# Gated linear attention with a routed feed-forward layer on one core: attention output computed transposed, routing by compares, more resident expert weights

## Chip, cores and metric

The kernel runs on one core of a Trainium2 chip. The metric is the device time of one execution in microseconds; three runs of the kernel before are given. Everything is float32.

## What is computed

The input is 2 x 512 tokens of 256 numbers, kept as eight tiles of 128 tokens. First comes gated linear attention with 16 heads of 16 and chunks of 64 tokens:

```python
q, k, v = heads(x @ Wq), heads(x @ Wk), heads(x @ Wv)
gk = heads(log_sigmoid(x @ Wg1 @ Wg2 + bg2) / 16)
...
    o_inter = einsum('bhld,bhdv->bhlv', Q * scale * exp(G), S)
    A = where(tril, einsum('bhld,bhsd->bhls', Qh, Kh), 0.0)
    o_intra = einsum('bhls,bhsv->bhlv', A, V)
    S = S * exp(glast) + einsum('bhld,bhlv->bhdv', Ks, V)
o = o * rsqrt(mean(o * o over the 16 of a head) + EPS) * norm_w
o = (o * silu(x @ Wgate)) @ Wo
x1 = layernorm(x + o)
```

Then a mixture of experts on x1: scores are the softmax of `x1 @ gate_w.T` over 64 experts; each token takes its best 6; each expert holds at most 64 tokens, in the order of their numbers, and what comes later is dropped. An expert is `(silu(g) * u) @ down` with 96 hidden units; the result is weighted by the score. A shared expert of 192 units sees every token. The output is the layernorm of x1 plus the routed and the shared part.

## The kernel before, in words

The five engines each run an instruction stream written out by hand, with semaphores between them; nothing is reordered, so the order in each `tile_step`, `pair_step` and `shared_step` is the order on the engine. PE is the matmul engine, ACT is ScalarE, DVE is VectorE, POOL is GpSimd, SP issues most DMAs.

**Tile steps.** `tile_step(i)` works on several tiles at once: state product, attention and gate of tile i, projections of tile i+1 (and part of i+2), output projection, residual and layernorm of tile i-1, routing of tile i-2. On PE a step begins with `state(i)`, eight small products into `PX`. In the answers these names stand for: `QK` the PSUM bank with q and k (and with K transposed by `t_k`, copied back by ACT's `ev_k` into `w_r`); `VO` the bank with the values and then the attention output; `tA` the output transposed (`t_o`) and projected (`out_proj`); `tB` the gate and the decay; `SC` the scores; `X7` (shown as `X`) x1 transposed and the router's logits; `PX` the state and the routing count. ACT's `soft`, `ev_v` and `decays` make the decay's logarithm, lay the values out (`Vbd`, `Vz`) and make the exponentials `EQ` and `EK`; `spread_q` lays Q out for the scores; `gate_in` squares the attention output. DVE masks the scores (`causal`), keeps the state (`queried_state`, `closing_state`) and does the routing.

The attention of a tile has the masked scores as stationary operand and the values as moving one:

```python
mm(OG[c * C:(c + 1) * C, u * 32:(u + 1) * 32], Am[:, 2 * g + c, j, :],
   Vbd[par][:, 8 * c + u, :], u == 0, False)
```

**Routing.** `top8` and `max_index` give a token's experts; a one-hot array of 128 x 6 x 64 (`oh`) is made, summed to `sel`, PE counts with a triangle of ones how many earlier tokens chose each expert, and the count is picked out through the one-hot array again (`pm`, `pos`). GpSimd's `dispatch` then writes each token's row to its six slots in HBM, one indirect DMA per choice (`slot_rows<-rows,slot_u`). Before, the slot table is filled with empty rows (`slot_rows<-filler`), and the table of results with zeros; GpSimd issues that second fill in `fill_choice_rows`, between the coefficients (`fc`) of tile 1 and of tile 2.

**Pairs.** Two experts make a pair of 128 slot rows. SP loads the slot rows of a pair into one of six buffers (`gx`, seen as `late`), `pair_step` transposes them, multiplies, applies silu, multiplies again, and GpSimd scatters the results (`choice_rows<-soft,dest`); one buffer of results is free again when its scatter has landed (`d_put`). Pairs 4 to 27 run in a loop of twelve bodies, the others are written out. Of the 32 pairs' weights (640 KB each) pairs 0 to 13 are loaded during the tile steps, pairs 27 to 31 after the last attention, and pairs 14 to 26 are streamed into freed places while pairs run (`weight_place`).

**Shared expert and end.** The shared part of tiles 0 to 4 (`EARLY`) runs before the pairs, under the scatters, that of tiles 5 to 7 (`LATE`) after them. At the end the six result rows of a token are loaded, summed in halves on DVE (`halves`) and by identity matmuls on PE, and normalised.

## Time and profile before

| | us |
|---|---|
| median of 3 runs | 235.09 |
| lowest, highest | 232.78, 235.18 |
| the profiled execution: time | 236.81 |
| the profiled execution: span in the profile | 235.0 |
| PE busy in the span | 210.6 (90%) |
| DVE, ACT, GpSimd busy | 149.2, 130.1, 93.0 |

The span is what the profile covers; the execution's time has 1.8 us around it. Rows of the timeline give start and duration of an instruction or of a run of like ones; on PE a matmul in float32 leaves two records, and the last one's duration includes its way through the array, so the cost of a group is read from its start to the next group's start. Square brackets at a row's end give idle time of the engine before it and what ended it. PEclk 1.00 is the full 2.4 GHz, 0.50 is 1.2 GHz.

### The profile page before, as it was taken

To read this page: it belongs to the slowest core of one execution; us is meant where nothing else is said; L and a number is where in the kernel's file an instruction comes from. 1 tells how busy PE (TensorE), PEld (TensorE's weight loads), DVE (VectorE), ACT (ScalarE), POOL (GpSimd) and SP (SyncE) were. 2 spreads that over 40 slices of the span, in tenths; PEclk is the share of its full clock that TensorE was granted. 3 is DMA by queue.
4 is the path that set the end of the run, shared out by engine and by line. 5 is a ranking of instruction groups with operands and counts; after the bars stand their busy time and mean duration, and the time that the engine had idled before them with its cause. 6 is when DMAs were issued, how large, how long until landed. Compare 5 with 4: busy or idle time off the path is not lost.

```text
span 235.0 us, 5417 instructions
## 1 busy us (share of the span) xinstructions
PE 210.6 (90%) x1712; PEld 158.1 (67%) x1712; DVE 149.2 (63%) x594; ACT 130.1 (55%) x395; POOL 93.0 (40%) x120
## 2 busy tenths in 40 slices
PE   2989999979999999989665997999999999897993
PEld 1857878857878788877544974555655565595772
DVE  0138584597989898989856332465555655425894
ACT  2476687767979798784536012465555655412221
POOL 8100001603727272736577740254446545510000
PEclk9999999999999999999997796799999999997999
DMA  5999999999995728211890005369999992149961
GB/s 175 350 363 227 233 172 306 417 397 420 366 369 217 251 98 262 99 54 65 294 374 18 6 3 168 80 174 323 406 404 411 406 373 82 68 151 417 419 242 67
DMA packets 22905, 57.17 MB, mean 243 GB/s; under 512 B 3557, under 2 KB 13531, under 8 KB 22754
## 3 DMA queue, kind: packets, MB, share of 16 engines
q1 hardware_dynamic: 17922, 41.89, 54.0%
q0 software_dynamic: 4960, 14.99, 16.7%
q8 instruction: 12, 0.20, 0.4%
q14 instruction: 11, 0.09, 0.1%
HBM read 36.35 MB, written 22.76 MB: 252 GB/s over the span
## 4 chain that ended last, share of the span: by engine, by line
PE 47%; DMA 17%; DVE 13%; POOL 8%; issue 6%; ACT 5%; SPq 3%; DVEq 0%; POOLq 0%
DMA slot_rows<-filler 13%; PE VO L448 10%; PE QK L448 9%; POOL slot_rows L417 6%; PE SC L448 5%; PE tB L448 4%; PE PX L448 4%; SPq L308 3%; PE X L448 3%; DVE x1T_all L1196 3%; DMA choice_rows<-soft,dest 3%; PE tB L689 2%; PE tA L689 2%; PE tA L448 2%; POOL choice_rows L398 2%
## 5 line engine op out<-in xcount | busy, mean ns | idle before, releaser
L417 POOL DMA_INDIRECT slot_rows<-rows,slot_u x48 | 48.1, 1002 | 38.4 <-ACT rows L736 23.9
L439 POOL DMA_INDIRECT choice_rows<-soft,dest x32 | 31.1, 971 | 37.1 <-DVE dest L1188 20.5
L448 PEld LDWEIGHTS QK<-xT,w_r 128*128 128x128 f32 x128 | 17.0, 209 | 0.8 <-issue 0.4
L448 PE MATMUL QK<-xT,w_r 128*128 128x128 f32 x128 | 17.5, 295 | 0.0
L448 PE MATMUL SC<-w_r,Kbd 128*128 128x256 f32 x64 | 15.3, 381 | 2.0 <-issue 1.1
L448 PE MATMUL QK<-w_r,Sst 128*64 128x192 f32 x128 | 14.9, 357 | 0.0
L448 PE MATMUL VO<-w_r 128*64 128x32 f32 x256 | 14.8, 224 | 0.0
L448 PEld LDWEIGHTS VO<-w_r 128*64 128x64 f32 x256 | 13.9, 138 | 1.2 <-issue 0.3
L448 PEld LDWEIGHTS SC<-w_r,Kbd 128*128 128x128 f32 x64 | 12.0, 190 | 3.9 <-issue 2.4
L448 PE MATMUL VO<-w_r,Sst 128*64 128x192 f32 x128 | 14.6, 351 | 0.0
L736 ACT ACTIVATE w_r<-Qh 32x256 f32<-32x256 f32 x32 | 13.1, 411 | 1.7 <-DVE Qh L1036 1.4
L968 DVE COPY_PREDICATED w_r<-cst,SC 128x1024 f32<-128x1024 int32 x8 | 10.4, 1304 | 4.8 <-PE SC L448 4.4
L448 PE MATMUL VO<-w_r,xT 128*64 128x256 f32 (+1 forms) x128 | 13.1, 347 | 0.0
L1020 DVE SCALAR_TENSOR_TENSOR soft<-tB,soft 128x512 f32<-128x512 f32 x8 | 5.5, 690 | 11.1 <-ACT soft L781 10.6
L409 POOL TENSOR_TENSOR fc<-fa,fb 128x2 f32<-128x2 f32 x16 | 3.3, 234 | 22.8 <-ACT fb L803 22.8
L736 ACT ACTIVATE w_r<-VO 64x256 f32<-64x256 f32 x32 | 12.0, 374 | 0.3
L1175 DVE TENSOR_TENSOR Sst<-Sst,QK 128x96 f32<-128x96 f32 x16 | 4.1, 254 | 12.3 <-ACT Sst L921 12.3
L448 PE MATMUL PX<-w_r,Sst 96*64 96x256 f32 x64 | 10.4, 403 | 0.7 <-DVE Sst L1171 0.7
L448 PEld LDWEIGHTS VO<-w_r,xT 128*64 128x64 f32 x128 | 9.2, 142 | 2.4 <-issue 0.4
L935 ACT ACTIVATE vf_ln<-mvf,cst 128x1 f32<-128x1 f32 x8 | 2.4, 294 | 15.3 <-DVE mvf L1203 15.3
L448 PEld LDWEIGHTS QK<-w_r,Sst 128*64 128x64 f32 x128 | 8.5, 145 | 3.3 <-issue 1.4
L448 PE MATMUL tB<-wg,xT 128*128 128x256 f32 x32 | 10.0, 439 | 0.7 <-DMA wg<-in_wg 0.7
(161 smaller groups left out, 524.6 us busy)
## 6 DMA issues: line engine op xcount, KB each, us to landing
w_r<-in_experts SPq DMA_DIRECT2D x32, 640.0 KB, 7.7
w_r<-choice_rows SPq DMA_DIRECT2D x8, 768.0 KB, 9.3
slot_rows<-filler SPq DMA_DIRECT2D x1, 4384.0 KB, 30.2
late<-slot_rows SPq DMA_DIRECT2D x32, 137.0 KB, 4.9
choice_rows<-zeros POOLq DMA_DIRECT2D x4, 768.0 KB, 15.4
choice_rows<-zeros POOLq DMA_DIRECT2D x2, 1536.0 KB
late<-in_x SPq DMA_DIRECT2D x1, 1024.0 KB, 8.8
result<-Sst SPq DMA_DIRECT2D x8, 128.0 KB, 1.7
```

The lines of the kernel that those rows point to most:

```text
L308: sp.dma_start(t, w).then_inc(s[n], 16)
L398: pool.dma_start(parts.rearrange("(p a) n -> p a n", p=P)[:, a * K:b * K, :].rearrange("p (a b) n -> p a (b n)", b=3), zeros[:, :].unsquee ...
L409: pool.tensor_tensor(fc[par][:, c, :], a, b, ALU.mult).then_inc(s["fc"], 1)
L417: pool.indirect_dma_start(slots, bass.IndirectOffsetOnAxis(ap=slot_u[par][:, k:k + 1], axis=0), rows[par][:, :], None, bounds_check=last_slot,
L439: pool.indirect_dma_start(parts, bass.IndirectOffsetOnAxis(ap=dest[q][:, :], axis=0), eo[q][:, :], None, bounds_check=last_part, oob_is_er ...
L448: return pe.matmul(o, a, b, start=start, stop=stop, skip_group_check=True)
L689: last = pe.transpose(XTb[k % 2][:, c * P:(c + 1) * P], gx[:, k % GXR, c * P:(c + 1) * P], ident)
L736: return act.activation(o, i, ACT.Copy)
L968: dve.copy_predicated(Am[:, :, :, :], caus.unsqueeze(1).unsqueeze(1).to_broadcast([P, 4, 4, C]), SC[:, :, :].rearrange("p u (j t) -> p u j ...
L1020: dve.scalar_tensor_tensor(lsg[:, :], tB[:, :], 0.0, z_ln[:, :], ALU.min, ALU.subtract).then_inc(s["gk"], 1)
L1175: dve.tensor_tensor(hid[:, q, :], sg[:, q, :], GUb[q][:, I:2 * I], ALU.mult).then_inc(s["hid"], 1)
L1196: dve.tensor_tensor(half_sum[m % 2][:, :], cin[m][:, 0:K // 2 * HID], cin[m][:, K // 2 * HID:K * HID], ALU.add)\
```

## The change

- Attention output is made transposed (head dimension on partitions): values and state are now the stationary operands, scores and queries the moving ones. The sixteen products write 32 partitions by 64 columns each, the four of the state 128 by 64. The gate is computed transposed as well. The transposes `t_o` and their copy `ev_o` go; the mean of squares over a head is now a matmul of the squares with a block matrix (`mean_squares`), and ACT's logarithm and exponential run over 256 columns where they had 16.
- The values are projected once (two matmuls) where they were projected twice in two layouts (eight); `ev_v` copies them in six pieces where it had four.
- Layernorm statistics of x1 come from `bn_stats` on DVE, not from a squaring pass on ACT. x1 is written straight into `rows`, which now holds all eight tiles, so three copies on ACT a tile go.
- Routing: `choose` selects by compares with the sixth-best logit (ties by index), `give_places` masks the count (with the slot number built in) and takes its eight largest, so slots come out without a one-hot array. A slot row has 282 words, it had 274.
- A tile step has another order on each engine; step 6 has one of its own; the last step handles both remaining tiles, and there is one step less.
- Weights of pairs 22 to 31 (ten, it was five) are loaded after the last attention, five of them into the space of buffers that are dead by then; eight pairs are streamed, it was thirteen. The pair loop is written out. One more tile of the shared expert (six) runs before the pairs.

On PE a middle step ends like this in the kernel before (`QK<-cst,w_r` is `t_k`, `tA<-cst,of` is `t_o`, `X<-gwT,x1T` the logits, `PX<-w_r` the next step's state product):

```order
L448 MATMUL PX<-sel,cst 128x64
L448 MATMUL PX<-sel_acc,cst 128x64
L557 MATMUL X<-cst,x1s 128x128 x2
L448 MATMUL QK<-xT,wg 16x128 x2
L448 MATMUL tB<-wg,xT 128x256 x2
L448 MATMUL SC<-w_r,Kbd 128x256 x4
L448 MATMUL tB<-low,wg 128x128 x2
L456 MATMUL QK<-cst,w_r 128x128 x2
L474 MATMUL tA<-cst,of 128x128 x2
L448 MATMUL X<-gwT,x1T 128x64 x2
L448 MATMUL PX<-w_r 32x64 x8
```

And so in the changed kernel, on the same engine at the same place (`spare` is the block of memory in which xT, the gate's weights, Q and others now lie; `tA<-sq,cst` is `mean_squares`):

```order
L445 MATMUL QK<-spare,wg 16x128 x2
L445 MATMUL tB<-spare 128x128 x4
L445 MATMUL tA<-sq,cst 128x256
L445 MATMUL PX<-sel,cst 128x64
L445 MATMUL PX<-cst 128x64
L553 MATMUL X<-cst,rows 128x128 x2
L445 MATMUL SC<-w_r,spare 128x256 x4
L445 MATMUL X<-gwT,x1T_all 128x64 x2
L445 MATMUL tB<-low,wg 128x128 x2
L453 MATMUL QK<-cst,w_r 128x128 x2
L445 MATMUL PX<-w_r 32x64 x8
```

The transposes of K are now the last work before the next state product, the logits stand ahead of the decay, and mean squares stands ahead of count and x1.

On ACT the same step has, from the decays (`fb`) to the next K copy (`w_r<-QK`), in the kernel before:

```order
L803 ACTIVATE fb<-Dc 128x4
L785 ACTIVATE dev,vsum<-y,nmean 128x256
L787 ACTIVATE v_ln<-vsum,cst 128x1
L789 ACTIVATE rstd<-v_ln 128x1
L842 ACTIVATE e,esum<-lg,nmx 128x64
L843 ACTIVATE e<-mx,nmx 128x8
L736 ACTIVATE w_r<-Qh 32x4x64 x4
L740 ACTIVATE sq<-VO 128x256
L736 ACTIVATE low<-QK 16x128
```

and in the changed kernel:

```order
L804 ACTIVATE fb<-spare 128x4
L788 ACTIVATE v_ln<-mvy,cst 128x1
L790 ACTIVATE rstd<-v_ln 128x1
L741 ACTIVATE w_r<-spare 32x4x64 x4
L745 ACTIVATE sq<-VO 128x256
L741 ACTIVATE low<-QK 16x128
L827 ACTIVATE e,esum<-lg,nmx 128x64
L828 ACTIVATE e<-mx,nmx 128x8
```

The deviation pass is gone and the softmax stands behind the squares; the spreading of Q still stands ahead of them.

Step 6 on PE in the changed kernel, from its state product to the count of tile 5, which goes into `X`:

```order
L445 MATMUL PX<-w_r 32x64 x8
L445 MATMUL tA<-wo,ofT 128x256 x2
L445 MATMUL VO<-w_r,spare 128x256 x2
L445 MATMUL QK<-spare,w_r 128x128 x8
L445 MATMUL VO<-w_r 32x64 x16
L445 MATMUL VO<-spare 128x64 x4
L445 MATMUL PX<-sel,cst 128x64
L445 MATMUL PX<-cst 128x64
L445 MATMUL tA<-sq,cst 128x256
L553 MATMUL X<-cst,rows 128x128 x2
L445 MATMUL X<-gwT,x1T_all 128x64 x2
L445 MATMUL SC<-w_r,spare 128x256 x4
```

The count of tile 4 stands here ahead of mean squares, behind which x1, logits and scores wait.

The core of the diff:

```diff
-RING_FIRST, RING_END = HEAD - 2, NP - TAIL + 1
+RING_FIRST, RING_END = 2, 22
 FIRST = RING_FIRST + RING
-EXTRA = NP - RING_END
+EXTRA = 5
+MORE = NP - RING_END - EXTRA
...
-    c[:, C_TRI:C_TRI + P] = p[:, None] < p[None, :]
+    c[:, C_TRI:C_TRI + P] = NOWHERE * (p[:, None] == p[None, :]) - 1.0 * (p[:, None] < p[None, :])
...
             sp.wait_ge(s["og"], NT)
+            sp.wait_ge(s["U"], 2 * NT - 1)
+            sp.wait_ge(s["prefilled"], 16)
+            for k in range(GXR):
+                sp.wait_ge(d_put[k], 16)
             for q in range(RING_END, NP):
                 load_weights(q)
...
+            def mean_squares(m, par):
+                pe.wait_ge(s["sq"], m + 1)
...
+                mm(MS, blk, sq[:, :], True).then_inc(s["ms"], 1)
...
+                for c in range(KC):
+                    last = mm(VO[:, 0:HID], xT[:, m, c, :], wv[:, c, :], c == 0, c == KC - 1)
                 last.then_inc(s["Vp"], 1)
...
-                        mm(OG[c * C:(c + 1) * C, u * 32:(u + 1) * 32], Am[:, 2 * g + c, j, :],
-                           Vbd[par][:, 8 * c + u, :], u == 0, False)
+                        mm(OT[32 * j:32 * j + 32, g * P + c * C:g * P + (c + 1) * C], Vbd[par][:, 8 * c + u, :],
+                           Am[:, 2 * g + c, j, :], c == 0 and g == 0, False)
...
-                        last = mm(OG[c * C:(c + 1) * C, g * P:(g + 1) * P], Qh[par][:, g, c * C:(c + 1) * C],
-                                  Tst[c][:, g, :], False)
+                        last = mm(OT[:, g * P + c * C:g * P + (c + 1) * C], Tst[c][:, g, :],
+                                  Qh[par][:, g, c * C:(c + 1) * C], False)
...
-            def top8(m, par):
+            def choose(m, par):
                 dve.wait_ge(s["lg"], m + 1)
                 dve.nop(nofuse=True)
                 dve.max(mx8[:, :], lg[:, :]).then_inc(s["mx"], 1)
...
+                dve.tensor_scalar(tied[:, :], eiota, rows[:, m, ICOL + K - 1:ICOL + K], None, ALU.is_le).then_inc(s["upto"], 1)
...
+            def give_places(m, par):
+                dve.wait_ge(s["cum"], m + 1)
+                dve.tensor_tensor(room[:, :], CNT[m], bound, ALU.is_gt).then_inc(s["room"], 1)
+                dve.tensor_tensor(sel_acc, sel_acc, sel[:, :], ALU.subtract).then_inc(s["acc"], 1)
+                dve.wait_ge(s["room"], m + 1)
+                dve.tensor_tensor(place[:, :], CNT[m], room[:, :], ALU.mult).then_inc(s["v"], 1)
+                dve.wait_ge(s["v"], m + 1)
+                dve.max(rows[:, m, VCOL:VCOL + 8], place[:, :]).then_inc(s["places"], 1)
```

## Rows read from the trace of the kernel before

**Rows 1.** Busy times of a middle step, in the view by stretches of time.

```profile
82.87:95.59 12.72, 12.72 (x127) 10.66 (x126) 11.45 (x41) 10.71 (x35) 6.64 (x9) 1.00 0.53 171
```

**Rows 2.** Timeline: start us, us, engine, line, operation; PE from 94.61 to 102.53.

```profile
94.61 0.44 PE L456 MATMUL QK<-cst,w_r 128*128 128x128 f32 x2
...
94.89 0.38 PE L474 MATMUL tA<-cst,of 128*128 128x128 f32 x2
...
95.11 0.56 PE L448 MATMUL X<-gwT,x1T 128*128 128x64 f32 x4
...
95.59 0.43 PE L448 MATMUL PX<-w_r 128*32 128x64 f32 x16
95.95 1.57 PE L448 MATMUL VO<-w_r,xT 128*64 128x256 f32 x16
97.45 1.13 PE L448 MATMUL tA<-wo,oT 128*128 128x256 f32 x4
98.42 1.95 PE L448 MATMUL QK<-xT,w_r 128*128 128x128 f32 x16
100.29 1.67 PE L448 MATMUL VO<-w_r 128*64 128x32 f32 x29
...
102.53 0.43 PE L448 MATMUL PX<-sel,cst 128*128 128x64 f32 x2
```

**Rows 3.** The fill of the slot table in the chain of work, then the timeline behind it.

```profile
9.17 30.21 DMA slot_rows<-filler
...
39.98 4.63 POOL L398 DMA_DIRECT2D choice_rows<-zeros  x6 [15.10 <-DMA slot_rows<-filler]
...
45.02 0.61 DVE L1003 SCALAR_TENSOR_TENSOR Tst<-Sst,fc,cst 128x128 f32<-128x128 f32 x2 [2.35 <-POOL fc L409]
```

**Rows 4.** Timeline of ACT in the same step.

```profile
95.09 0.38 ACT L736 ACTIVATE w_r<-QK 128x256 f32<-128x256 f32 x1 [1.07 <-PE QK L456]
...
96.04 0.61 ACT L773 ACTIVATE soft<-tB 128x512 f32<-128x512 f32 x1
...
100.22 0.40 ACT L799 ACTIVATE EK<-Dc 128x256 f32<-128x256 f32 x1
...
102.74 1.67 ACT L736 ACTIVATE w_r<-Qh 32x256 f32<-32x256 f32 x4
104.44 0.38 ACT L740 ACTIVATE sq<-VO 128x256 f32<-128x256 f32 x1
```

**Rows 5.** Timeline: GpSimd's scatters from tile 4's first, and PE's first pair.

```profile
106.96 0.99 POOL L417 DMA_INDIRECT slot_rows<-rows,slot_u  x1 [4.54 <-ACT rows L736]
...
137.89 0.97 POOL L417 DMA_INDIRECT slot_rows<-rows,slot_u  x1 [0.30 <-issue]
...
142.32 0.44 PE L689 MATMUL tA<-cst,late 128*128 128x128 f32 x2 [1.84 <-DMA late<-slot_rows]
```

**Rows 6.** PE alone, by stretches of 3.4 us: busy, granted clock, DMA.

```profile
122.40:125.80 3.40, 1.09 (x6) 1.00 0.22 73
...
139.50:142.90 3.40, 1.53 (x7) 1.00 0.47 130
142.90:146.30 3.40, 3.30 (x15) 0.51 0.53 159
```

**Rows 7.** Chain of work in the pairs: start us, us, engine, tile, line.

```profile
143.32 1.55 PE QK L448 x8
...
151.27 0.84 PE VO L448 x8
...
175.42 0.80 PE QK L448 x8
...
200.21 0.82 PE QK L448 x8
```

**Rows 8.** Timeline of DVE: a wait inside the pairs, and the first sum.

```profile
162.25 0.23 DVE L1182 SCALAR_TENSOR_TENSOR junk<-late,cst 128x6 f32<-128x6 f32 x1 [0.61 <-DMA choice_rows<-soft,dest]
...
213.46 0.95 DVE L1196 TENSOR_TENSOR x1T_all<-w_r 128x768 f32<-128x768 f32 x1
```

More of the change, by code:

```diff
@@ L200, in build @@
         erec = sb("erec", [P, 1])
[L201 removed]
+        tied = sb("tied", [P, E])
         sel = sb("sel", [P, E])
[L203 to L210 removed]
+        room = sb("room", [P, E])
+        place = sb("place", [P, E])
+        slot_u = [sb(f"slot_u{m}", [P, K], U32) for m in range(NT)]
+        w_at = [w_r[:, at, :] for at in range(FIRST + EXTRA)] + [spare[:, n * WN:(n + 1) * WN] for n in range(MORE)]
+        w_gu = [views(w, (2 * KC, 2 * I))[0] for w in w_at]
+        w_dn = [views(w[:, GUN:WN], (2, HID))[0] for w in w_at]
         gxT = Sst[:, 0:2, :]
@@ L634, in tile_step @@
                 now, nxt, prev = alive(i, NT), alive(i + 1, NT), alive(i - 1, NT)
-                start, end = isinstance(i, int) and i == -1, isinstance(i, int) and i >= NT - 1
+                start, last, after = i == -1, i == NT - 1, i == NT
                 if now:
                     state(i, par)
+                if i == NT - 2:
+                    out_proj(i - 1, 1 - par)
                 if nxt and not start:
                     values(i + 1, 1 - par)
-                if prev:
+                if prev and i != NT - 2:
                     out_proj(i - 1, 1 - par)
+                if after:
+                    count(i - 2, par)
+                    shared_in(0, range(1, SM))
                 if nxt:
@@ L664, in tile_step @@
                     output_gate(i + 2, par)
+                if i == NT - 2:
+                    count(i - 2, par)
+                if now and not last:
+                    mean_squares(i, par)
+                if alive(i - 2, NT) and i < NT - 2:
+                    count(i - 2, par)
+                if prev:
+                    t_x1(i - 1, 1 - par)
+                if last:
+                    mean_squares(i, par)
+                if after:
+                    shared_in(1, range(0, 1))
+                if i == NT - 2:
+                    logits(i - 1, 1 - par)
                 if nxt and not start:
                     scores(i + 1, 1 - par)
+                if prev and i != NT - 2:
+                    logits(i - 1, 1 - par)
+                if last:
+                    shared_in(0, range(0, 1))
                 if alive(i + 2, NT):
@@ L670, in tile_step @@
                     t_k(i + 1, 1 - par)
-                if prev and end:
-                    logits(i - 1, 1 - par)
-                if now:
-                    t_o(i, par)
-                if prev and not end:
-                    logits(i - 1, 1 - par)
+                if i == NT - 2:
+                    count(i - 1, 1 - par)
+                if after:
+                    shared_in(1, range(1, SM))
+                    count(i - 1, 1 - par)
             run_tiles(tile_step)
@@ L846, in tile_step @@
                 now, nxt, prev = alive(i, NT), alive(i + 1, NT), alive(i - 1, NT)
-                last, end = isinstance(i, int) and i == NT - 1, isinstance(i, int) and i >= NT
-                if prev and not end:
-                    ev_o(i - 1, 1 - par)
-                if alive(i - 2, NT) and not (end and i == NT):
-                    ev_logits(i - 2, par)
-                start = isinstance(i, int) and i == -1
+                start, last, after = i == -1, i == NT - 1, i == NT
                 if nxt:
@@ L856, in tile_step @@
                         ev_v(i + 1, 1 - par)
+                if i == NT - 2:
+                    ln_std(i - 1, 1 - par)
+                if nxt:
                     decays(i + 1, 1 - par)
-                if last or end:
-                    fill_rows(i - 2, par)
-                if last:
-                    gate_in(i, par)
-                if end:
-                    softmax(i - 2, par)
-                if prev:
+                if prev and i != NT - 2:
                     ln_std(i - 1, 1 - par)
```

477 lines of the change are left out of this document (201 added, 276 removed).

## The prediction

> **What bounds the kernel now.** I read the busy shares of one middle step first [rows 1]: it lasts 12.72 us, and PE is busy in all of it (DVE 11.45, ACT 10.71). The step is one PE queue without a hole, as the starts of its groups show [rows 2]. Three other limits stand around the steps. At the front the fill of the slot table ends just before 39.98, GpSimd then issues six DMAs until 44.6, and only after them makes the coefficients of tile 2, for which DVE waits 2.35 us [rows 3]: what is saved before that instant is lost. At the back GpSimd issues the scatters of tiles 4 to 7, 24 of them, 0.97 each and 0.30 between, from 106.96 to a last one at 137.89, with 1.5 us of holes in all; PE gets the first pair at 142.32, 4.43 us after the last issue [rows 5]. Then come 34 pair steps, PE-bound at 1.77 us (24.8 us for 14 pairs [rows 7]), and a tail that starts with the first sum on DVE at 213.46 [rows 8].
>
> **PE work in a step.** Costs are distances between starts [rows 2]. Values: 1.50 now; the two new 128x256 matmuls have the form of the output projection, 0.97, so -0.53. Attention: the sixteen of 32 columns with the four of the state take 2.24 (100.29 to 102.53). The new sixteen have the form of the eight state products at 95.59 (32 stationary columns, 64 moving, four places in turn), 0.36 for eight, so 0.72; the new four are 128x64, as the logits' two at 0.48, so 0.96; together 1.68, -0.56. Transposes of the output: -0.22. Mean squares, one 128x256 matmul: half of 0.97, +0.49. Gate: four 128x128 matmuls are half of q and k's eight (1.87), 0.94 for 0.97, -0.03. Sum -0.85: 11.87 us of PE work. Bounds for the sixteen: 0.36 (all of the eight's time being start-up) and 1.6 (2.24 less the 0.64 of the old four: no gain at all).
>
> The Trainium skill, TensorEngine Tiling (Array Packing), Performance Considerations, advises this very swap of operands where one side has 32 columns, for up to four times. By that the sixteen would cost 0.4 and PE's work would be 11.55 (an estimate); the state row shows about half that gain, and the sum goes by the row.
>
> **Why the step doesn't shrink.** The new order takes covers away. First, the transposes of K now stand last in the step. Today PE fills the time until their copy is back with the output's transposes and the logits. From the transposes' start (94.61) over the copy on ACT (from 95.09, 0.38) to the state product (95.59) it is 0.98 [rows 2, 4]; 0.28 of that is the transposes' own, so 0.70 per step becomes idle. Second, mean squares needs ACT's squares, which stand behind the spreading of Q (1.70, from 102.74 to 104.44 [rows 4]). Counted from the state product, the softplus begins 0.57 earlier (three copies that stood between are gone), the V copies take 0.23 more (four at half width for two at full), so EK's exponential starts at +4.3 for +4.63 and ends at +4.7; Kh and Qh follow on DVE, 0.8 for the two 256-column passes at 0.4 each, so the spreading runs from +5.5 to +7.2 (today +8.85), and mean squares can start at +7.7. PE is through with the gate at +7.33: 0.37 idle. The period is 11.87 + 0.70 + 0.37 = 12.94, against 12.72. If the squares come early it is 12.57; with attention at its upper bound 13.5. DVE loses the one-hot work, some 1.9 us, off the path.
>
> Front: a row of the filler grows by 8 of 274 words, and the 30.21 us of the fill [rows 3] by at most 0.9. The steps up to tile 2 end in the same wait. From the coefficients to tile 3's state product it is 12.4 today (45.0 to 57.4) and, by the same count of DVE, ACT and PE groups, about 13.0 then. With three more steps at +0.22 the state product of step 6 (95.59 now) comes 1.6 later (0 to 3).
>
> **The last steps.** In step 6 PE has no gate to fill in with, and the count of tile 4 stands ahead of mean squares. PE is through with attention at +5.9 after the state product, the choice of tile 4 ends on DVE near +8.2: PE idles 2.4 us, and all that follows (x1, logits, scores, the count of tile 5) goes hand to hand between engines. I get the state product of tile 7 at +15.4 (12.0 now). It hides behind GpSimd: tile 4's scatters begin near +10.3 (11.37 now), tile 5's are ready at +17.2 and wanted at +18. Tile 6's come at +28.3 where +25.6 is wanted, tile 7's follow at +36.0, the last issue at +42.4; today it is +42.3 (137.89 less 95.59). Without a hole it would be +39.7; tile 6 gives that away.
>
> **Clock.** PE was busy 1.09 of 3.4 us ahead of the drop to 1.2 GHz at 125.8, and 1.53 of 3.4 ahead of the one that halves the first pairs' clock [rows 6]. In step 6 I have 1.8 busy of 6 us, and in step 7 less, so I expect the lower clock there once or twice; each costs up to 2.5 us of PE time, of which some 3 us together reach the scatters of tiles 6 and 7. The bounds are 0 and 5.5 (every PE group from step 6's scores to tile 7's count at twice its time). The Trainium skill, TensorE: Matmul & The Clock Gate, Part 1, has the clock fall after an idle stretch and rise after a busy one; these rows agree.
>
> **Pairs and tail.** A sixth shared tile moves ahead of the pairs, 2.6 us more PE work, so PE ends that part about 13.7 after the last count, and the slot rows arrive 13.0 after it: up to 1.5 us later in all (taken 1.2), but PE then goes into the pairs without the idle stretch. Today the first gate-up starts at 143.32 and the fourth pair's at 151.27 [rows 7]; three pairs at 1.77 and the start-up's 0.6 would put it at 149.2: -2.0. Five fewer streamed loads: the DVE wait for a free result row at 162.25 [rows 8] falls among the first eight streamed loads, which stay; after them the pace is 1.77 whether loads run or not. So 0, with 1 us as a bound. The ten loads ahead of the pairs run while the queues are idle today. Constants in place of registers: today's last pairs have no registers and the same pace, so 0. One late tile less: DVE goes straight from the last base row into the first sum at 213.46, and the loads of the summands were landing just then: -0.5 at most; against it a longer idle PE and up to 1.5 us at the lower clock: +0.3.
>
> **Sum.** +1.6 (steps), +3 (clock in steps 6 to 8), +1.2 (shared part), -2.0 (clock in the pairs), +0.3 (tail): +4.1. Of the first three some will lie beside each other, 0.7 by my reckoning: +3.4. The profiled execution has a span of 235.0 and a time of 236.8; the median of the runs is 235.09, and the difference is put on that: **238.5 us**.
>
> **Rivals.** (a) No change: the clock holds in steps 6 to 8; +1.6 + 0.5 - 2.0 + 0.3 = +0.4, 235.5. For it: the drops depend on where PE's idle time falls. (b) Faster: PE's queue decides after all, the squares and K's copy come in time. Four steps give 4 x 0.85 = -3.4, less 1 for the front, tile 6 in time another -2.6, the clock -2.0: -7 at best, half of that likely: 231. It decides once the period is below 12.4. For it: ACT loses five passes and DVE 1.9 us a step. Against it: the 0.70 is a chain of three rows with nothing beside it. (c) Much slower: the low clock stays from step 6 into the shared part; +1.6 + 5.5 + 3 - 2 = +8, 243. For it: PE's small share in steps 7 and 8. (d) The swap of operands does nothing on PE: +0.5 a step more, 240.5.
>
> **Chances.** My forecast with (d) 0.34, (a) 0.27, (b) 0.29, (c) 0.10. Range 230.0 to 242.0, from most of (b) to short of (c); the forecast's own is 236.5 to 241. One per cent (2.35 us) is about what a measurement can tell here. Of the forecast's 0.34 next to none falls within it, (a) gives 0.27, the edges the rest: faster 0.29, within 0.28, slower 0.43.
>
> **What the profile after would show.** Right: 12.6 to 13.2 us between state products in steps 3 to 5; PE idle ahead of the state product, released by ACT's K copy, and ahead of mean squares; attention at 45 ns a matmul; step 6 three us longer with a wait for the selection; a hole on GpSimd ahead of tile 6; low clock inside steps 6 to 8 and none at the first pairs; pair pace 1.77. Wrong: a period under 12.4, or a last scatter less than 41 us after step 6's state product.

## The result and the profile after

The changed kernel takes 239.46 us in the median of 4 runs (237.73 to 239.64), the kernel before, on the same chip, 234.20 (4 runs, 232.78 to 235.18): **2.1% slower, ratio 1.0207 with the 95% interval 1.0147 to 1.0266**. The forecast was 238.5, within 230.0 to 242.0. Total and sign came as forecast, but two of the terms missed by 2.4 us each, in opposite directions. Medians, here and below, are of all runs, while the ratios leave out runs over 1.5% above the fastest of their kernel; the profiled executions of shared_5, best and best_hold below are such runs, and I use their traces for distances alone.

The profiled execution took 239.64 us, its span is 237.8, against 236.8 and 235.0 before. Cut at events that both traces have (gate-up is a pair's first matmul with weights, onto `QK` or `VO`), the 2.8 us of span lie so (the rows of before are in [rows 2, 5, 7, 8]; the end of the pairs there is the last pair's second matmul at 204.10):

| from | to | before | after | difference | forecast |
|---|---|---|---|---|---|
| start | state product of step 6 | 95.59 | 94.83 | -0.76 | +1.6 |
| there | last scatter issued | 42.30 | 47.76 | +5.46 | +3.1 |
| there | first gate-up of a pair | 5.43 | 5.97 | +0.54 | +1.2 |
| there | fourth gate-up | 7.95 | 5.32 | -2.63 | -2.0 |
| there | second matmul of the last pair | 52.83 | 52.35 | -0.48 | 0 |
| there | end of the span | 30.90 | 31.57 | +0.67 | +0.3 |

(The 3.1 is 42.4 for 42.3, and 3 of clock.) The differences of +0.54, -0.48 and +0.67 are no larger than executions differ by (see under Experiments). Three views carry the reading. The first is the busy time of every engine by step, from one state product to the next; the columns are those of [rows 1].

```profile
82.15:94.83 12.68, 11.85 (x118) 10.05 (x119) 10.76 (x38) 9.76 (x31) 6.36 (x9) 1.00 0.52 174
94.83:113.03 18.20, 14.19 (x107) 11.73 (x107) 11.62 (x44) 10.31 (x32) 9.77 (x12) 0.72 0.21 75
113.03:147.62 34.59, 28.24 (x208) 24.58 (x208) 16.62 (x65) 7.98 (x24) 18.90 (x20) 0.85 0.60 221
```

The first row is a middle step (the one ahead of it has the same numbers within 0.02): 12.68 us where it took 12.72 [rows 1], though PE has 0.87 us less to do. The second is step 6, 18.20 where it took 12.00, and the clock column says 0.72. The second view is PE's timeline in step 5 and step 6.

```profile
82.51 1.13 PE L445 MATMUL VO<-w_r,spare 128*128 128x256 f32 x4
83.47 1.03 PE L445 MATMUL tA<-wo,ofT 128*128 128x256 f32 x4
...
86.22 0.65 PE L445 MATMUL VO<-w_r 128*32 128x64 f32 x32
86.80 1.10 PE L445 MATMUL VO<-spare 128*128 128x64 f32 x8
87.84 0.60 PE L445 MATMUL QK<-spare,wg 128*16 128x128 f32 x4
...
89.89 0.70 PE L445 MATMUL tA<-sq,cst 128*128 128x256 f32 x2 [0.35 <-ACT sq L745]
90.42 0.36 PE L445 MATMUL PX<-sel,cst 128*128 128x64 f32 x2
...
91.07 1.89 PE L445 MATMUL SC<-w_r,spare 128*128 128x256 f32 x8
...
93.92 0.44 PE L453 MATMUL QK<-cst,w_r 128*128 128x128 f32 x2
94.83 0.43 PE L445 MATMUL PX<-w_r 128*32 128x64 f32 x16 [0.47 <-ACT w_r L741]
...
99.76 1.10 PE L445 MATMUL VO<-spare 128*128 128x64 f32 x8
103.69 0.69 PE L445 MATMUL PX<-sel,cst 128*128 128x64 f32 x2 [2.83 <-DVE sel L1029]
...
104.60 1.17 PE L445 MATMUL tA<-sq,cst 128*128 128x256 f32 x2
...
106.67 1.11 PE L445 MATMUL X<-gwT,x1T_all 128*128 128x64 f32 x4 [0.47 <-ACT x1T_all L741]
108.28 3.75 PE L445 MATMUL SC<-w_r,spare 128*128 128x256 f32 x8 [0.50 <-issue]
...
113.03 0.43 PE L445 MATMUL PX<-w_r 128*32 128x64 f32 x16
```

Before, the row at 82.87 to 95.59 had no hole at all; now every middle step has two, of 0.35 ahead of mean squares and of 0.47 ahead of the state product. In step 6 the count of tile 4 waits 2.83 us for DVE's selection, and all that stands behind it runs at half speed: the four matmuls of the scores (eight records) take 3.75 us where they took 1.89 in step 5. The third view is GpSimd's timeline: the second fill, with DVE's first use of the coefficients behind it, then the first scatters of tiles 4, 5 and 6 and the last one of all.

```profile
38.88 4.64 POOL L392 DMA_DIRECT2D choice_rows<-spare  x6 [13.35 <-DMA slot_rows<-spare]
43.54 0.36 POOL L403 TENSOR_TENSOR fc<-fa,fb 128x2 f32<-128x2 f32 x2
43.93 0.61 DVE L972 SCALAR_TENSOR_TENSOR spare<-Sst,fc,cst 128x128 f32<-128x128 f32 x2 [0.35 <-POOL fc L403]
...
106.93 1.00 POOL L412 DMA_INDIRECT slot_rows<-rows,slot_u  x1 [5.62 <-DVE rows L1048]
115.63 0.98 POOL L412 DMA_INDIRECT slot_rows<-rows,slot_u  x1 [1.08 <-DVE rows L1048]
128.43 0.98 POOL L412 DMA_INDIRECT slot_rows<-rows,slot_u  x1 [5.38 <-DVE rows L1048]
...
142.59 0.98 POOL L412 DMA_INDIRECT slot_rows<-rows,slot_u  x1 [0.31 <-issue]
```

DVE waits 0.35 us for the coefficients where it waited 2.35 [rows 3]: the fill ended earlier, and the steps ahead end later than before (tile 2's state product at 44.05 for 42.80). Tile 4's scatters begin when they did before (106.96 [rows 5]). Nearly all of the loss behind them is the hole of 5.38 us ahead of tile 6; before, the holes in that series came to 1.5.

The clock by stretches (columns as above) shows three low ones between step 6 and the shared part, and then 78 us at full speed where before the first pairs were at half [rows 6]:

```profile
102.40:112.60 10.20, 7.93 (x25) 6.26 (x25) 5.11 (x23) 4.34 (x15) 4.45 (x5) 0.51 0.15 47
...
119.40:126.20 6.80, 5.52 (x23) 5.10 (x23) 2.81 (x11) 2.02 (x7) 2.95 (x3) 0.52 1.02 399
...
133.00:136.40 3.40, 3.04 (x10) 2.64 (x11) 2.13 (x10) 0.12 (x1) 2.48 (x4) 0.55 0.85 333
136.40:214.90 78.50, 73.92 (x600) 49.63 (x598) 37.55 (x237) 35.80 (x103) 37.04 (x38) 1.00 0.58 194
214.90:221.70 6.80, 5.46 (x13) 4.39 (x14) 3.52 (x6) 0.50 (x2) 0.00 (x0) 0.53 1.02 425
```

The pairs, by the first and fourth gate-up on PE:

```profile
148.56 0.87 PE L445 MATMUL QK<-w_r,Sst 128*64 128x192 f32 x8 [0.35 <-ACT Sst L741]
...
153.88 0.87 PE L445 MATMUL VO<-w_r,Sst 128*64 128x192 f32 x8
```

And DVE, in the pairs and at the first sums:

```profile
168.67 0.23 DVE L1137 SCALAR_TENSOR_TENSOR junk<-late,cst 128x6 f32<-128x6 f32 x1 [0.90 <-DMA choice_rows<-soft,dest]
...
215.22 0.96 DVE L1151 TENSOR_TENSOR w_r<-w_r 128x768 f32<-128x768 f32 x1 [2.17 <-DMA w_r<-choice_rows]
217.08 0.96 DVE L1151 TENSOR_TENSOR w_r<-w_r 128x768 f32<-128x768 f32 x1 [0.90 <-DMA w_r<-choice_rows]
```

The first pairs no longer run at half speed. In the tail DVE now waits for the summands twice, 2.17 and 0.90 us, where before it went straight from the last base row into the first sum [rows 8] and waited 0.36 ahead of the second.

### The profile page after: what moved, and what is told of

Read it like the earlier page. It is cut to its first block, busy times and chain, and to the rows that moved or that the text cites. A ratio compares the mean times of both kernels' runs of the same rounds, so it can differ in the third digit from the quotient of the medians.

```text
span 237.8 us, 5036 instructions
## 1 busy us (share of the span) xinstructions
PE 205.9 (87%) x1648; PEld 158.8 (67%) x1648; DVE 141.5 (59%) x568; ACT 122.0 (51%) x363; POOL 92.8 (39%) x120
## 4 chain that ended last, share of the span: by engine, by line
PE 50%; ACT 20%; DVE 17%; DMA 7%; issue 4%; SPq 1%; DVEq 0%; POOLq 0%; POOL 0%
PE SC L445 12%; ACT w_r L741 9%; PE QK L445 7%; PE tB L445 6%; PE VO L445 5%; PE X L445 4%; PE PX L445 4%; DMA choice_rows<-soft,dest 4%; PE tA L445 4%; DVE w_r L1151 2%; PE tB L694 2%; PE tA L694 2%; PE SC L700 2%; DMA w_r<-choice_rows 2%; ACT soft L784 2%
## 5 line engine op out<-in xcount | busy, mean ns | idle before, releaser
L445 PE MATMUL SC<-w_r,spare 128*128 128x256 f32 x64 | 17.1, 414 | 1.9 <-ACT w_r L741 1.4
L445 PEld LDWEIGHTS QK<-spare,w_r 128*128 128x128 f32 x128 | 17.1, 209 | 0.6 <-issue 0.2
L445 PE MATMUL QK<-spare,w_r 128*128 128x128 f32 x128 | 17.4, 294 | 0.0
L445 PEld LDWEIGHTS SC<-w_r,spare 128*128 128x128 f32 x64 | 12.7, 208 | 3.9 <-issue 2.2
L741 ACT ACTIVATE w_r<-VO 64x128 f32<-64x128 f32 (+1 forms) x48 | 14.6, 305 | 1.0 <-PE VO L445 0.5
L741 ACT ACTIVATE w_r<-spare 32x256 f32<-32x256 f32 x32 | 13.2, 414 | 3.0 <-DVE spare L1005 2.8
L445 PE MATMUL SC<-w_r,cst 128*128 128x256 f32 x24 | 8.6, 514 | 3.6 <-DVE w_r L1151 3.6
L445 PE MATMUL tB<-spare 128*128 128x128 f32 x64 | 10.2, 307 | 1.0 <-DMA wg<-in_wg 1.0
L700 PE MATMUL SC<-cst,Sst 128*96 128x128 f32 x32 | 9.9, 310 | 0.8 <-DVE Sst L1130 0.8
L445 PE MATMUL SC<-sdT,sh_h 96*128 96x256 f32 x32 | 9.5, 422 | 0.9 <-DVE sh_h L1056 0.8
```

What stands on the lines that cost most here:

```text
L445: return pe.matmul(o, a, b, start=start, stop=stop, skip_group_check=True)
L700: pe.transpose(HTb[p % 2][0:I, 0:P], hid[:, p % 2, :], ident).then_inc(s["hTp"], 1)
L741: return act.activation(o, i, ACT.Copy)
```

## Experiments

Eleven kernels ran. Executions of one kernel lie up to 2.5% apart (the kernel before: 232.78 to 238.65 in one set of 11). A part of it is the front, where traces of nearly the same front differ for two reasons. One is PE's clock: in hold_clock_6, shared_5 and ring_27 the granted clock was 0.50 from 16 to 18 us, where the changed kernel's was 1.00, the first tile's scores took 3.5 us for 1.97, and step 6 began at 96.3, where it began at 94.7 to 95.1 in the changed kernel, hold_clock, count_last and choose_early. In hold_clock_6:

```profile
15.60 3.52 PE L445 MATMUL SC<-w_r,spare 128*128 128x256 f32 x8 [1.36 <-ACT w_r L743]
```

The other is the fill of the slot table, which let GpSimd go on at 38.0 to 42.3; in best, where it was 42.3, DVE waited 5.28 us for the coefficients behind it. So beside each ratio to the kernel before I give distances inside the trace that don't hold the front: **B**, from step 6's state product to the last scatter (before 42.30, after 47.76), and **R**, from the same product to the end of the span (before 139.41, after 142.97). B repeats: shared_5 and ring_27 have the changed kernel's order on PE up to the last scatter, and both have 47.73. The stretches behind it repeat less well. Over the nine traces with the pairs and the shared tiles as in the changed kernel, last scatter to first gate-up is 5.3 to 6.9, first to fourth gate-up 5.31 to 5.35, from there to the last pair's second matmul 51.9 to 54.0, and the rest 30.3 to 31.6; so a difference of 1 or 2 us in R alone says little.

### hold_clock and hold_clock_6: the clock in step 6

```diff
                 if i == NT - 2:
+                    for _ in range(11):          # hold_clock_6: range(6)
+                        mm(SC[:, 0, :], ident, cst[:, 0:HID], True)
                     count(i - 2, par)
```

> The changed kernel, with eleven extra matmuls of 128x256 on TensorE in step 6, ahead of the count of tile 4, into a bank that nobody reads before it is overwritten. They fill the 2.83 us that PE waits there for the selection. Clock theory: the granted clock falls at about 102.5 because PE idles there; with PE kept busy it stays at full speed, the count, mean squares, x1, logits and scores of step 6 take half as long, the state product of tile 7 comes 3 us earlier (+15.4 after that of step 6 where it is +18.2) and the time falls by 3 us, to about 236.4 beside 239.4. Waiting theory: the queues between the engines decide and the lower clock lies beside their waits; the time falls by under 1 us. If the clock falls anyway, the extra matmuls at half speed cost 2 to 3 us more.

Measured 239.66 us (239.28 to 240.43), ratio 1.0223 (1.0093 to 1.0354), B 47.56: eleven matmuls were too many and hid the answer, though the clock did stay full until 109.

> As hold_clock, with six extra matmuls in place of eleven. Eleven took 4.97 us at full clock, 0.45 each, which pushed the count of tile 4 from 103.69 to 105.78 and so hid the answer; six take 2.7 us and end when the selection comes. In hold_clock the clock stayed full as long as PE was busy and fell at 109 only, when PE had been idle for 1.5 us in front of the scores. Clock theory: with the count on time (103.7) and the clock full, mean squares, x1, logits and scores take half of what they take in the changed kernel, the state product of tile 7 comes at +15 to +16 for +18.2, and the time falls by 2 to 3 us. Waiting theory: the fall comes a little later all the same, at the scores, and under 1 us is gained.

Measured 239.20 us (238.84 to 239.47), ratio 1.0192 (1.0115 to 1.0269). PE in step 6, whose state product here is at 96.33:

```profile
102.20 2.81 PE L445 MATMUL SC<-cst 128*128 128x256 f32 x12
105.19 0.43 PE L445 MATMUL PX<-sel,cst 128*128 128x64 f32 x2 [0.18 <-DVE sel L1031]
...
108.64 1.97 PE L445 MATMUL SC<-w_r,spare 128*128 128x256 f32 x8 [0.96 <-issue]
...
112.51 0.43 PE L445 MATMUL PX<-w_r 128*32 128x64 f32 x16
...
118.86 1.06 PE L445 MATMUL tA<-sq,cst 128*128 128x256 f32 x2
```

The count is on time (+8.86, as in the changed kernel), the scores take 1.97 for 3.75, and the state product of tile 7 comes at +16.18 for +18.20: step 6's low clock is worth 2.0 us to step 6. But B is 46.42, only 1.3 less: the clock falls one step later (mean squares of tile 7 at 118.86 takes 1.06 for 0.60). R is 141.37, 1.6 less. In the time that is not to be told from nothing; in the traces the 1.6 us are lost in front of step 6, which begins 1.5 us later here (96.33 for 94.83) for the low clock at 16 us. So neither theory has the whole: the low clock is a cost of its own, kept off in one step it comes in the next, and the order costs more than it.

### count_last: the count behind mean squares and x1

```diff
-                if i == NT - 2:
-                    count(i - 2, par)
                 if now and not last:
                     mean_squares(i, par)
 ...
                 if prev:
                     t_x1(i - 1, 1 - par)
+                if i == NT - 2:
+                    count(i - 2, par)
```

> The changed kernel, with the count of tile 4 in step 6 moved on TensorE behind the mean squares of tile 6 and the transposes of tile 5's x1; no other engine's order is changed, and the choice of tile 4 on DVE stays as late as it is. Theory A (the count at the head of PE's queue holds up all that follows): mean squares start at 101.3 and the transposes at 101.6, ACT spreads Q from 103.3, scores start near 105.0 where they now start at 108.3, the state product of tile 7 comes at +13 to +15 for +18.2, and the time falls by 3 to 4 us. Theory B (the late choice on DVE decides, whatever stands first on PE): ACT's softmax still waits for it at 102.3, x1's copy and the spreading of Q with it, and the time falls by under 1.5 us. Theory C (GpSimd hides it): no change at all.

Measured 235.72 us (10 runs, 233.65 to 238.54), ratio 1.0045 (0.9988 to 1.0102): the loss is gone but for what a measurement can't tell. B is 43.60, R 137.69, less than before's 139.41. PE in step 6 (state product at 94.71):

```profile
101.21 0.70 PE L445 MATMUL tA<-sq,cst 128*128 128x256 f32 x2 [0.47 <-ACT sq L745]
...
103.56 0.43 PE L445 MATMUL PX<-sel,cst 128*128 128x64 f32 x2 [1.43 <-DVE sel L1029]
...
104.78 1.97 PE L445 MATMUL SC<-w_r,spare 128*128 128x256 f32 x8
...
108.32 0.43 PE L445 MATMUL X<-sel,cst 128*128 128x64 f32 x2 [1.35 <-DVE sel L1029]
...
108.91 0.43 PE L445 MATMUL PX<-w_r 128*32 128x64 f32 x16
```

Theory A holds. The selection comes no earlier (the count starts at +8.85), but mean squares and x1's transposes stand in the gap, ACT can copy x1 and spread Q meanwhile, and the scores start 3.4 us earlier (+10.07 for +13.45). The idle of 2.83 has become two of 0.47 and 1.43, the clock stays full in step 6, and the state product of tile 7 is at +14.20. One place in PE's queue was worth 4.2 of the 5.46 us in B. A part of that is the clock again; hold_clock_6 puts this part at 1.3 to 2.

### choose_early: the choice at the head of DVE's step

```diff
+                if i == NT - 2:
+                    choose(i - 2, par)
                 if now:
                     queried_state(i, par, 0)
 ...
-                if alive(i - 2, NT) and i <= NT - 2:
+                if alive(i - 2, NT) and i < NT - 2:
                     choose(i - 2, par)
```

> As count_last, and on DVE the choice of tile 4 is moved in step 6 from behind the decayed keys to the head of the step, as soon as its logits are there. Theory A: nothing in step 6 waits for a selection any more; the state product of tile 7 comes at about +12.8, the clock stays at full speed there, GpSimd's first scatter of tile 4 comes 2 us earlier and the hole of 5.4 us ahead of tile 6 shrinks to 1 to 3; the time falls by 5 us, to 234.5. The price is 1.8 us of DVE ahead of the state update, of which up to 1.4 can reach x1 and the decay. Rival: this price and the remaining hand-offs eat it, and it is no better than count_last.

Measured 235.25 us (10 runs), ratio 1.0004 (0.9953 to 1.0055), B 45.03, R 139.5: no better than count_last, as the rival had it. The choice ahead of the state update pushes the decay, K and Q back; PE idles 0.99 ahead of mean squares in a place where the clock then fell (the scores took 3.58), and the state product of tile 7 is at +14.96.

### keys_squares: the two holes of the middle steps

```diff
                 if nxt and not start:
                     scores(i + 1, 1 - par)
+                if nxt and not start:
+                    t_k(i + 1, 1 - par)
 ...
                 if alive(i + 2, NT):
                     decay_in(i + 2, par)
-                if nxt and not start:
-                    t_k(i + 1, 1 - par)
 ... on ACT:
-                    if nxt and not start:
-                        spread_q(i + 1, 1 - par)
                     if now:
                         gate_in(i, par)
+                    if nxt and not start:
+                        spread_q(i + 1, 1 - par)
```

(`ev_k` moves with `t_k`, ahead of the copy of the logits; `t_k` also waits for the low-rank copy, which shares its PSUM bank.)

> The changed kernel, with the transposes of K moved in every step from its end to right behind the scores (with ACT's copy of them ahead of the copy of the logits), and with ACT taking the squares of the attention output ahead of the spreading of Q. Theory of the prediction: the 0.47 us of idle ahead of the state product and the 0.36 ahead of mean squares are waits that the new order uncovered; both go, the period falls from 12.68 to PE's own 11.85, and four steps at 0.83 give 3.3 us. Rival: DVE (10.8 busy of 12.7) and ACT take over and leave half or less, 0 to 1.6 us; or what is gained ahead of step 6 is given back in the scatters, as GpSimd's queue ends last there.

Measured 236.78 us (4 runs, 236.16 to 238.64), ratio 1.0132 (0.9957 to 1.0308), too wide to settle the time. The trace settles the period:

```profile
86.18 0.60 PE L445 MATMUL QK<-spare,wg 128*16 128x128 f32 x4 [0.21 <-DVE spare L1009]
...
87.70 0.60 PE L445 MATMUL tA<-sq,cst 128*128 128x256 f32 x2
88.60 0.43 PE L445 MATMUL PX<-sel,cst 128*128 128x64 f32 x2 [0.30 <-DVE sel L1033]
...
92.39 0.43 PE L445 MATMUL PX<-w_r 128*32 128x64 f32 x16
```

Both holes are gone, and smaller ones stand in their place, 0.21 and 0.30, both behind DVE. The period is 12.18 (80.21 to 92.39), 0.50 less: PE's idle time falls from 0.83 to 0.51, and its busy time from 11.85 to 11.67. Both theories get a part: the holes were the new order's, and DVE is next. Step 6 starts 2.4 us earlier than in the changed kernel and B is 46.53, R 142.01.

### shared_5 and ring_27: what surrounds the pairs

```diff
-        EARLY = range(0, 6)
-        LATE = range(6, NT)
+        EARLY = range(0, 5)
+        LATE = range(5, NT)
```

> The changed kernel with five shared tiles ahead of the pairs and three behind them, as before, in place of six and two. The prediction has the sixth tile at up to +1.5 for the later start of the pairs and -2.0 for the full clock in the first of them. By it PE is through 2.6 us earlier, waits for the slot rows, and the first pairs run at the lower clock: first gate-up 0.5 to 1.2 earlier, the fourth 1 to 2 later, a tile of 2.6 us more behind the pairs, of which the wait for the summands covers 2: 0 to +2.5 us in all. Rival: the clock doesn't depend on it and the earlier start counts: -1.

Measured 239.98 us (6 runs), ratio 1.0207 (1.0130 to 1.0284): in the time, nothing. In the trace it is what was expected, and it cancels in part: last scatter to first gate-up 5.47 (5.97 in the changed kernel), first to fourth gate-up 7.80 (5.32), second matmul of the last pair to the end 30.77 (31.57). So the sixth tile gives 2.5 us in the first pairs, which is clear of what executions differ by; the 0.5 that it costs ahead of the pairs and the 0.8 behind them are not.

```profile
148.41 0.44 PE L694 MATMUL tA<-cst,late 128*128 128x128 f32 x2 [1.75 <-DMA late<-slot_rows]
...
149.52 1.55 PE L445 MATMUL QK<-w_r,Sst 128*64 128x192 f32 x8
...
152.15 1.55 PE L445 MATMUL VO<-w_r,Sst 128*64 128x192 f32 x8
```

PE waits 1.75 us for the slot rows, and the gate-up of the first two pairs takes 1.55 for 0.87.

```diff
-RING_FIRST, RING_END = 2, 22
+RING_FIRST, RING_END = 2, 27
```

> The changed kernel with five fewer resident pairs: five loads fewer ahead of the pairs and five more, of 640 KB each, streamed among them (13 for 8), as before. The prediction has this at 0, with 1 us as a bound. By it the pace of 1.755 us per pair stays and the time is within 0.5 us of the changed kernel. Rival: the streamed loads cost DMA time beside the slot rows, some pair waits for its weights or for a free result row, +1 us or more.

Measured 241.51 us (6 runs, 239.67 to 241.57), ratio 1.0267 (1.0197 to 1.0336), which overlaps the changed kernel's. Fourth gate-up to the last pair's second matmul is 53.24 for 52.35. In this trace DVE has a long wait that the changed kernel's trace doesn't have:

```profile
188.54 0.23 DVE L1137 SCALAR_TENSOR_TENSOR junk<-late,cst 128x6 f32<-128x6 f32 x1 [1.02 <-DMA choice_rows<-soft,dest]
```

A scatter of results lands late, DVE waits for the free result row and PE behind it. But hold_clock_6 has all ten resident pairs and such a second wait too, at 181.95 us, and 53.77 us for the same stretch:

```profile
181.95 0.22 DVE L1139 SCALAR_TENSOR_TENSOR junk<-late,cst 128x6 f32<-128x6 f32 x1 [1.24 <-DMA choice_rows<-soft,dest]
```

With the pairs unchanged the stretch varies from 51.9 to 54.0, and 53.24 lies inside. What the five resident pairs are worth is not shown: it is lost in what executions differ by.

### best, best_count8, best_hold, best_hold_5: a version that beats both

best takes keys_squares and count_last together, and adds in step 6:

```diff
 ... on ACT:
                     gate_in(i, par)
-                    softmax(i - 2, par)
                     ev_x1(i - 1, 1 - par)
                     spread_q(i + 1, 1 - par)
+                    softmax(i - 2, par)
 ... on PE, from the end of step 6 to the next step's:
                     state(i, par)
+                if last:
+                    count(i - 2, par)
```

> The changed kernel with all that the runs so far point to: the transposes of K behind the scores and the squares ahead of the spreading of Q (keys_squares: period 12.18 for 12.68); in step 6 the count of tile 4 behind mean squares and x1 (count_last); ACT copies x1 and spreads Q ahead of the softmax of tile 4; and the count of tile 5 stands behind the state product of tile 7 in place of ahead of it, where PE waited 1.35 us in count_last. If the two gains add up (2.4 us ahead of step 6, 4 us in it, 2 more from the last two moves, of which GpSimd's 24 scatters hide what falls below 136.5 less 2.4 for the last one), the last scatter is issued at 132 to 135 for 142.6 and the time is 230 to 233. Rival: the clock falls in some of the executions, as it did in choose_early, and takes 2 to 3 us back.

Measured 235.81 us (12 runs, 233.32 to 238.15), ratio 1.0009 (0.9956 to 1.0063); B 44.29, R 137.89. The state product of tile 7 comes at +12.99, but the granted clock is 0.50 from 115.6 to 125.6, and tile 6's first scatter comes 17.1 us behind that product (15.4 in the changed kernel): what step 6 gained, steps 7 and 8 gave back, and B is no better than in count_last. The last scatter, expected at 132 to 135, was issued at 141.60; 4.9 us of that are the front, where step 6 began at 97.31 for 92.4, behind the fill that ended at 42.3.

```diff
+                if after:
+                    count(i - 2, par)
                 if prev and i != NT - 2:
                     out_proj(i - 1, 1 - par)
-                if after:
-                    count(i - 2, par)
 ... on DVE give_places and weigh of tile 6 likewise ahead of post_stats
```

> best, and in step 8 the count of tile 6 stands ahead of the output projection of tile 7 on TensorE, and DVE gives tile 6 its places ahead of tile 7's sum and statistics. In best the choice of tile 6 ended at 123.03, its count started at 124.13 behind the projection, the places followed the statistics, and GpSimd had its first scatter of tile 6 at 127.44, after a hole of 3.28 us. Theory (the order in step 8 makes the hole): the scatter comes 2 to 2.6 us earlier, the hole goes below 1.3 us, and the last scatter comes 1.5 to 2 us earlier; counted from tile 3's state product to the end of the span it is 172.5 to 173.5 us for best's 174.4. Rival: the sixth shared tile holds PE until then, the pairs start as late as in best, and it is 174.4.

Measured 234.95 us (6 runs), ratio 0.9993 (0.9935 to 1.0051), B 45.05 for 44.29: the theory fails. From tile 3's state product to the end it is 176.5 us (57.04 to 233.5), more than the rival had. GpSimd's first scatters of tiles 6 and 7 in best_count8:

```profile
122.95 0.98 POOL L412 DMA_INDIRECT slot_rows<-rows,slot_u  x1 [2.15 <-DVE rows L1054]
132.55 0.98 POOL L412 DMA_INDIRECT slot_rows<-rows,slot_u  x1 [2.17 <-DVE rows L1054]
```

The hole ahead of tile 6 shrank from 3.28 to 2.15, and one of 2.17 opened ahead of tile 7, whose projection now stands behind a count that waits. The wait had moved; and the granted clock was 0.57 from 110 to 125, as the row under best_hold shows.

best_hold puts seven extra matmuls as in hold_clock into gaps (three in step 6, two ahead of `t_x1` and two ahead of `logits` in step 7):

```diff
+                if last:
+                    keep_busy(2)
                 if prev:
                     t_x1(i - 1, 1 - par)
                 if i == NT - 2:
+                    keep_busy(3)
                     count(i - 2, par)
 ...
+                if last:
+                    keep_busy(2)
                 if prev and i != NT - 2:
                     logits(i - 1, 1 - par)
```

> best_count8, with seven extra 128x256 matmuls in gaps of TensorE: three ahead of the count of tile 4 in step 6 (a gap of 1.44 us in best), two ahead of tile 6's x1 and two ahead of its logits in step 7 (gaps of 1.36 and 1.28). In best the clock fell at 115.8 and was back at 125.1, and so x1, mean squares, logits, the shared products and the projection of tiles 6 and 7 took twice their time. Clock theory: the low stretch in steps 7 and 8 goes, the chain to tile 6's and 7's places is 2 us shorter, the count of tile 7 comes 2 us earlier and with it the end of PE's shared part; 171 to 172 us from tile 3's state product to the end. Waiting theory: the hand-offs between ACT, DVE and PE decide, under 0.7 us.

Measured 232.73 us (6 runs, 231.22 to 237.16), ratio 0.9874 (0.9807 to 0.9940), against 0.9993 for best_count8 measured beside it; the ratio is of the four runs from 231.22 to 233.13, the other two took 236.09 and 237.16. One stretch of both, first best_count8, then best_hold:

```profile
110.00:125.00 15.00, 10.51 (x41) 8.41 (x42) 7.79 (x31) 3.29 (x12) 10.10 (x11) 0.57 0.84 311
```

```profile
110.00:125.00 15.00, 10.95 (x87) 8.55 (x87) 8.55 (x36) 3.52 (x13) 10.74 (x12) 0.89 0.80 283
```

The granted clock goes from 0.57 to 0.89, the state product of tile 7 to the last scatter from 32.05 to 30.07, and B from 45.05 to 43.05. In the time the seven matmuls are worth 1.2%, about 2.8 us. The clock theory is borne out as far as the last scatter. Behind it the trace doesn't show the gain: from 125 to 137 us the granted clock is 0.86 for 0.97, some of the shared part's products run at half speed there (131 to 134 us), and the first gate-up comes only 0.4 us earlier, counted from tile 7's state product (36.93 for 37.31). From tile 3's state product to the end it is 177.1 us, where 171 to 172 was expected, in an execution that took 4.4 us more than the median. So where the rest of the 2.8 us lies stays open.

> best_hold with five shared tiles ahead of the pairs instead of six. If the pairs wait for PE's shared part there (it took 14.4 us after the count of tile 7 and would end last, once the scatters are through early), this starts them up to 2 us earlier and gains up to 1; if they wait for the slot rows, it costs 1 to 2.5 as shared_5 against the changed kernel (first to fourth gate-up 7.8 us in place of 5.3, at the lower clock).

Measured **231.78 us** (6 runs, 229.89 to 235.14), ratio 0.9846 (0.9786 to 0.9906): 1.5% faster than the kernel before, and the best of all; it is not told apart from best_hold. Last scatter to first gate-up is 5.33 for 6.86 there, so the pairs had waited for PE's shared part, and first to fourth gate-up 6.52 for 5.31.

## Why the prediction came out where it did

**PE work in a step.** This step was right: forecast 11.87, measured 11.85. The sixteen attention products take 0.58 (86.22 to 86.80) where the sum had 0.72, the four of the state 1.04 for 0.96; together 1.62 for 1.68. Values 0.96 for 0.97, mean squares 0.53 for 0.49. Rival (d), that the swap does nothing on PE, falls. By the rule of the Trainium skill, TensorEngine Tiling (Array Packing), Performance Considerations, the sixteen would take 0.4 (an estimate); the trace's 0.58 lies in the middle between it and my row.

**Why the step doesn't shrink.** The mechanism was right, both holes stand where they were put: 0.35 ahead of mean squares (forecast 0.37), and 0.47 ahead of the state product, where 0.70 was forecast. That term was mis-sized: I took 0.28 for the transposes, the distance to the next start; with nothing behind them their whole 0.44 counts, and the chain was 0.91 for 0.98. Period 12.68 for 12.94, within its bounds. keys_squares shows the holes to be the order's. Rival (b) needed a period below 12.4 and didn't come.

**Front.** This step failed. The prediction had the state product of step 6 "1.6 later (0 to 3)"; it came 0.76 earlier, outside the bounds. In its parts: the three steps from tile 3 to step 6 changed by -0.04 (38.17 to 38.13) for +0.66; from tile 2's coefficients (43.54) to tile 3's state product (56.70) it grew by 0.37 for 0.6; and the fill, for which 0.3 of a possible 0.9 was in the sum, ended 1.1 earlier (38.88) though its rows are longer and it was issued 1.0 later. This last, 1.4 of the 2.4 us, is no merit of the change that I could show: the fill's end moves by more than that between executions. The steps up to tile 2, which the prediction let end in the same wait, ended 1.25 us later, and only 0.35 of that wait is left.

**The last steps.** This failed the other way: B was to grow by 0.1, and 3 more for the clock; it grew by 5.46. Of its parts, the PE idle of 2.4 ahead of the count was 2.83, the order of events and the hole ahead of tile 6 were as said; but the state product of tile 7 came at +18.2 for +15.4, tile 4's scatters at +12.1 for +10.3, tile 6's at +33.6 for +28.3. Two terms were mis-sized. The chain of hand-offs in step 6 is the smaller: with its clock full (hold_clock_6) tile 7's state product comes at +16.2, so 0.8 of the 2.8 us that it was late are the chain's and 2.0 the clock's. The larger, there and in steps 7 and 8, is the clock's: I had "once or twice" and 3 us. It was low from the moment PE had been idle, over all of the rest of step 6, and again in steps 7 and 8, 20 of 34 us. The two effects aren't apart: where PE waited, the clock fell, and the slower groups lengthened the next wait. No run held the clock over all of steps 6 to 8 in the changed order, so how the 5.46 divides between them stays open. count_last gives back 4.2 of the 5.46, hold_clock_6 1.3, and the seven matmuls of best_hold 2.0 after the order was mended. The Trainium skill, TensorE: Matmul & The Clock Gate, Part 1, has the clock fall after an idle stretch and rise after a busy one; the trace agrees (full until 109 in hold_clock while PE was kept busy, then low). Rival (a), the clock holding, falls. Rival (c), the low clock through into the shared part, came half true, in three stretches; the last of them ends at 136.4, in the first shared tiles.

**Pairs and tail.** Start of the pairs +0.54 for +1.2: PE went from its shared part into the first pair at 147.62 without a wait for the slot rows, 15.7 us after the last count (forecast 13.7). Full clock in the first pairs -2.63 for -2.0, shown by shared_5. Resident pairs -0.48 for 0, within the bound of 1 and inside what executions differ by there. Tail +0.67 for +0.3, inside it too: the clock is low from 214.9 to 221.7, before it was so only until 218.3, and DVE waits for the summands. Constants in place of registers can't be seen in any row.

**The sum.** +4.1 forecast, +3.4 taken; +2.8 between the two traces, +5.3 between the medians, since the profiled execution of before lay 2.6 above its median (236.8 for 234.20) and that of the changed kernel 0.2. The errors of -2.4 and +2.4 cancel, which is luck: the total came closer than its terms deserve.

## What to carry over

On an engine whose queue is full, moving an operation to the end of a step uncovers the hand-off behind it: look for what used to run while its result travelled. Where the last steps of a pipeline have less work, one waiting instruction at the head of the matmul queue costs its wait, then the clock, then the wait that the clock lengthens; put first what needs nothing, and only then fill what gaps remain. Cut two traces at common events before adding terms up, since equal totals can hide opposite errors; and look how far each stretch varies between traces that should be alike before a difference in it is given a cause.

## What was not expected of the hardware

- **A matmul without use can pay.** Seven extra 128x256 float32 matmuls, 0.45 us each at full clock, into a bank about to be overwritten, took the ratio from 0.9993 to 0.9874. Six in one step of the changed kernel took step 6 from 18.20 to 16.18 us and moved the time by nothing that could be told; the clock fell one step later, and of the 2.0 us 1.3 were left at the last scatter.
- **The fill of the slot table** (4.5 MB by one DMA, issued at 10.19) let GpSimd go on at 38.88, and at 38.0, 38.6, 39.0, 39.8 or 42.3 in other executions of nearly the same front. In best, with 42.3, DVE waited 5.28 us for it; in hold_clock, with 38.0, not at all.
- **A low clock in the first step is still felt at step 6.** In three of the traces the granted clock was 0.50 at 16 to 18 us, and the 1.5 us that the first tile's scores lost there were still missing at step 6.
- **The pairs stop on the other side of the streamed loads.** In no trace did a pair wait for its weights; it was the scatter of results, 128 rows, that landed late while loads were streamed or just behind the last, for waits of up to 1.4 us on DVE. That the loads delay it is not shown by a run of its own.
